# Seven routed batches in one row table, with their expert tiles run in two phases

## What was changed

All seven routed batches share one table in HBM and one output buffer, with 35 tiles at most (28 full ones and 7 for the remainders). The first phase stands behind batch 4 and runs 13 tiles that are full with certainty, since the 2,560 picks of five batches make 20 tiles and at most 7 of them are lost to the experts' remainders. The second phase runs the other 22 behind batch 6. All gathers stand behind the last of the 35 tiles. The zeroing of the regions' ends is done once, for the second phase. Finding a row's place in the output takes more VectorE instructions, and is done once. The orders of all engines and the places and numbers of the unread products of TensorE (FILL) are new.

```diff
 WARM = 18
 FILL = {
-    ('k', 0, 0): 6, ('xT', 2, 0): 17, ('k', 2, 0): 7, ('mT', 0, 2): 11, ('mT', 0, 3): 2,
-    ('x2T', 4, 0): 5, ('PV', 6, 6): 3, ('B', 7, 10): 1, ('td', 0, 13): 5, ('tg', 0, 15): 1,
-    ('td', 1, 5): 7, ('dd', 7, 0): 6, ('dd', 7, 7): 3,
+    ('k', 0, 0): 9, ('k', 1, 0): 12, ('A', 0, 0): 6, ('mT', 0, 1): 2, ('x2T', 7, 0): 14,
+    ('rt', 7, 0): 3, ('dg', 7, 5): 4, ('dd', 7, 7): 10,
 }
...
-GROUPS = ((0, 1, 2, 3, 4), (5, 6))
+
+GROUPS = ((0, 1, 2, 3, 4, 5, 6),)
+PHASES = (4, 6)
 
 DENSE = (7,)
 TOP = 2
-TILES = [TOP * S * len(g) // P + NE - 1 for g in GROUPS]
+ROUTED = len(GROUPS[0])
+AT_MOST = TOP * S * ROUTED // P + NE - 1
+FULL_FIRST = TOP * S * (PHASES[0] + 1) // P - (NE - 1)
+TILES = [FULL_FIRST, AT_MOST - FULL_FIRST]
+LAST_OF = [PHASES[0], ROUTED - 1]
+
+SPARE = NE - 1
 MOST = max(len(g) for g in GROUPS)
 PER_EXPERT = MOST * S // P
 STRIDE = MOST * S + P
...
-    "ys1.0-1 gx1.8 ys1.2 gx1.9-10 ys1.3 gx1.11 dx0 gx1.12 ys1.4-5 gx1.13 ys1.6 dx1 ys1.7 gx1.14 ys1.8-9 dx2 "
-    "ys1.10 dx3 ys1.11-13 dx4 ys1.14 dx5 dx6 dx7"
...
+    "mX6 mL6 tr0.0-1 gx0.0-7 ys0.0 mX7 gx0.8 ys0.1-2 gx0.9 mL7 gx0.10 ys0.3 gx0.11 ys0.4 gx0.12 ys0.5 zr0 zf0 "
+    "ys0.6-7 tr1.0-2 gx1.0-2 ys0.8-10 gx1.3-5 ys0.11 gx1.6-7 ys0.12 ys1.0 gx1.8 ys1.1-2 gx1.9-10 ys1.3-4 "
+    "gx1.11-12 ys1.5 gx1.13-14 ys1.6-7 gx1.15-16 ys1.8-10 gx1.17 ys1.11 gx1.18-19 ys1.12 gx1.20 ys1.13-14 gx1.21 "
+    "ys1.15-21 dx0 dx1 dx2 dx3 dx4 dx5 dx6 dx7"
...
-    "os6.2-7 ms7 res5 res6 mb5 rw5 sc5.0-1 rw6 os7.0-1 sc5.2-3 sc6.0 os7.2 sc6.1-3 os7.3-6 gb0.0-3 gb1.0-3 gb2.0 "
-    "os7.7 gb2.1-3 gb3.0-3 res7 gb4.0-3 gb5.0-3 gb6.0-3"
...
+    "sc3.2 os5.7 sc3.3 os6.0-1 mb4 res5 rw4 sc4.0-3 os6.2-7 ms7 mb5 rw5 sc5.0-3 res6 rw6 sc6.0-3 os7.0-7 res7 "
+    "gb0.0-3 gb1.0-3 gb2.0-3 gb3.0-3 gb4.0-3 gb5.0-3 gb6.0-3"
...
-    "da7.5 dc7.4 da7.6 cb6 da7.7 dc7.5-7"
...
+    "top4 res5 ad4 sr4 tab0 am7.10-12 o6.2-4 am7.13-14 o6.5 am7.15 o6.6-7 top5 ta0.0-1 ad5 oS6 ta0.2 sr5 res6 "
+    "ta0.3-6 top6 ta0.7 sr6 ta0.8 ad6 tab1 ta0.9 ga0 o7.0-1 ta0.10-11 o7.2-3 ta0.12 ta1.0 o7.4 ta1.1-12 o7.5 "
+    "ta1.13-14 o7.6 ta1.15-16 o7.7 ta1.17-19 oS7 ta1.20-21 res7 top7 da7.0 sr7 da7.1 we7 cb0 da7.2 dc7.0-1 cb1 "
+    "da7.3 dc7.2 da7.4 cb2 da7.5 dc7.3-4 da7.6 cb3 dc7.5 da7.7 dc7.6 cb4 dc7.7 cb5 cb6"
 )
...
-    "td1.12@7 dg7.0@2 tT1.14@0 td1.13@6 dg7.1@5 td1.14@3 dd7.0@4 dg7.2@7 dg7.3@1 dd7.1@6 dg7.4@0 dd7.2@2 dd7.3@3 "
-    "dg7.5@5 dg7.6@4 dd7.4@7 dg7.7@6 dd7.5@1 dd7.6@0 dd7.7@2"
...
+    "tT1.19@1 tg1.20@4 td1.18@5 tg1.21@0 wo7@2 tT1.20@3 td1.19@6 tT1.21@1 td1.20@7 td1.21@5 x2T7@4 rt7@0 dg7.0@3 "
+    "dg7.1@6 dg7.2@1 dd7.0@7 dd7.1@2 dg7.3@5 dg7.4@4 dd7.2@0 dg7.5@3 dd7.3@6 dg7.6@1 dd7.4@7 dg7.7@2 dd7.5@5 "
+    "dd7.6@0 dd7.7@4"
...
-                        last = GROUPS[b][-1]
+                        last = LAST_OF[b]
                         for par in range(2):
                             sp.wait_ge(scattered[par], 16 * TOP * TT * len(range(par, last + 1, 2)))
                             stand_alone(sp)
-                        sp.wait_ge(tails_cleared[b], 16 * NE)
-                        stand_alone(sp)
-                        sp.wait_ge(pad_cleared, 16 * len(GROUPS))
-                        stand_alone(sp)
+                        if b:
+                            sp.wait_ge(tails_cleared[0], 16 * NE)
+                            stand_alone(sp)
+                            sp.wait_ge(pad_cleared, 16)
+                            stand_alone(sp)
                     wait(sp, ready["tx"], n - NX + 1)
-                    sp.dma_start(xg[n % NX][:, :], xs_d[b][bass.ds(rows[b, k], P), :]).then_inc(xg_loaded[n % NX], 16)
+                    sp.dma_start(xg[n % NX][:, :], xs_d[bass.ds(rows[b, k], P), :]).then_inc(xg_loaded[n % NX], 16)
                 if stage == "ys":
                     n = tile_number(b, k)
                     sp.wait_ge(drained["td"], n + 1)
                     stand_alone(sp)
-                    sp.dma_start(ys_d[b][P * k:P * (k + 1), :], y_sb[n % NY][:, :]).then_inc(y_stored[n % NY], 16)
+                    sp.dma_start(ys_d[P * n:P * (n + 1), :], y_sb[n % NY][:, :]).then_inc(y_stored[n % NY], 16)
...
                 if stage == "gb":
-                    g, r, t = group_of(b), k // TT, k % TT
+                    r, t = k // TT, k % TT
                     if k == 0:
-                        pool.wait_ge(back_known, g + 1)
-                        stand_alone(pool)
-                        if b == GROUPS[g][0]:
-                            done = FIRST_TILE[g] + TILES[g]
+                        if b == 0:
+                            pool.wait_ge(back_known, 1)
+                            stand_alone(pool)
                             for n in range(NY):
-                                pool.wait_ge(y_stored[n], 16 * len(range(n, done, NY)))
+                                pool.wait_ge(y_stored[n], 16 * len(range(n, AT_MOST, NY)))
                                 stand_alone(pool)
                         wait(pool, out_done, TT * (b - 1))
                     nc.gpsimd.indirect_dma_start(
-                        yk[b % 2][:, r, t, :], None, ys_d[g][0:P * TILES[g], :],
+                        yk[b % 2][:, r, t, :], None, ys_d,
                         bass.IndirectOffsetOnAxis(ap=back_i[:, b, r, t:t + 1], axis=0)).then_inc(gathered[b % 2], 16)
 
...
                 if stage == "tab":
-                    words, step = WORDS[b], NTABSTEP * b
+                    words, step, first = WORDS[b], NTABSTEP * b, b == 0
                     j = words * PACK
                     dve.wait_ge(tab_step, step + 1)
                     wait(dve, pack_known, b)
-                    wait(dve, back_known, b)
-                    nc.vector.tensor_tensor(zrow_f[:, :], cnt[:, :], region, ALU.add).then_inc(tab_step, 1)
+                    if first:
+                        nc.vector.memset(taken[:, :], 0.0).then_inc(taken_set, 1)
+                    else:
+                        nc.vector.tensor_tensor(zrow_f[:, :], cnt[:, :], region, ALU.add).then_inc(taken_set, 1)
+
                     nc.vector.tensor_tensor(passed[:, :, :], cnt[:, :].unsqueeze(2).to_broadcast([P, NE, PER_EXPERT]),
-                                            full.unsqueeze(1).to_broadcast([P, NE, PER_EXPERT]), ALU.is_gt).then_inc(tab_step, 1)
+                                            (filled if first else full).unsqueeze(1).to_broadcast([P, NE, PER_EXPERT]), ALU.is_gt)\
+                        .then_inc(tab_step, 1)
+                    dve.wait_ge(taken_set, b + 1)
+                    dve.wait_ge(tab_step, step + 2)
+                    if not first:
+                        nc.vector.tensor_copy(zrow_i[0][:, :], zrow_f[:, :]).then_inc(zrow_known, 1)
+                    nc.vector.tensor_reduce(ntile[:, :], passed[:, :, :], AX.X, ALU.add).then_inc(tab_step, 1)
                     dve.wait_ge(tab_step, step + 3)
-                    nc.vector.tensor_copy(zrow_i[b][:, :], zrow_f[:, :]).then_inc(zrow_known, 1)
-                    nc.vector.tensor_reduce(ntile[:, :], passed[:, :, :], AX.X, ALU.add).then_inc(tab_step, 1)
-                    dve.wait_ge(tab_step, step + 4)
-                    nc.vector.tensor_tensor(sums[:, :, :], tri, ntile[:, :].unsqueeze(1).to_broadcast([P, NE, NE]), ALU.mult)\
+
+                    nc.vector.tensor_tensor(left[:, :], ntile[:, :], taken[:, 0:NE], ALU.add).then_inc(left_known, 1)
+                    nc.vector.tensor_tensor(steps[:, :], ntile[:, :], taken[:, 1:NE + 1], ALU.add).then_inc(tab_step, 1)
+                    dve.wait_ge(left_known, b + 1)
+                    nc.vector.tensor_tensor(sums[:, :, :], tri, left[:, :].unsqueeze(1).to_broadcast([P, NE, NE]), ALU.mult)\
                         .then_inc(tab_step, 1)
...
+                    if first:
+
+                        nc.vector.tensor_tensor(begins[:, :], upto[:, :], left[:, :], ALU.subtract).then_inc(taken_step, 1)
+                        nc.vector.tensor_scalar(ends[:, :], upto[:, :], float(TILES[0]), None, ALU.min).then_inc(taken_step, 1)
+                        dve.wait_ge(taken_step, 2)
+                        dve.wait_ge(tab_known, 1)
+                        nc.vector.scalar_tensor_tensor(out=taken[:, 0:NE], in0=begins[:, :], scalar=float(TILES[0]), in1=ends[:, :],
+                                                       op0=ALU.min, op1=ALU.subtract).then_inc(taken_step, 1)
+                        dve.wait_ge(taken_step, 3)
                 if stage == "ga":
...
+                    picks = is_rank[:, 0:ROUTED, :, :, :].rearrange("p b r t e -> p (b r t) e")
+                    places = row_f[:, 0:ROUTED, :, :].rearrange("p b r t -> p (b r t)")
+                    dve.wait_ge(tab_step, 2 * NTABSTEP)
+                    nc.vector.tensor_tensor(begun[:, 0:NE], upto[:, :], left[:, :], ALU.subtract).then_inc(back_step, 1)
+                    nc.vector.scalar_tensor_tensor(out=move[:, 0, :], in0=begins[:, :], scalar=float(P), in1=region,
```

(93 more changed lines are left out.)

## The computation

```python
x = x + _L0_attn_ref(_layernorm(x), Wq, Wk, Wv, Wo)
...
logits = hs @ router_gate.T
probs = softmax(logits)
topk_scores, topk_idx = jax.lax.top_k(probs, 2)
topk_scores = topk_scores / sum(topk_scores)
for e in range(8):
    m = (sorted_ids == e)[:, None]
    inter = inter + where(m, x, 0) @ expert_gate_up[e]
h = up * silu(gate)
for e in range(8):
    out_rows = out_rows + where(m, h, 0) @ expert_down[e]
out = zeros_like(hs).at[token_slots].add(out_rows * scores_sorted[:, None])
x = x + out
```

## The kernel as it stood

| | us |
|---|---|
| median of three runs | 372.89 (372.07 to 374.77) |
| the profiled execution | 373.19, of which its span is 371.1 |
| PE busy, of the span | 348.5 (94%) |
| PE busy in 210 to 240 of the span | 25.4 of 30 |
| PE busy in 240 to 336 | 93.9 of 96 |
| PE busy in 336 to 371.1 | 29.2 of 35.1 |
| last add on VectorE, start of a run of six in 2.82 us | 365.79 |

### Profiler output for the unedited kernel

How to read it: one execution, slowest core, us unless ns; L and a number is a source line. 1 busy time by engine, 2 the same in 40 slices (tenths; PEclk the granted TensorE clock), 3 DMA queues, 4 the chain that set the end, 5 groups by cost and what they waited for, 6 DMA issues and landing times.

```text
span 371.1 us, 9660 instructions
## 1 busy us (share of the span) xinstructions
PE 348.5 (94%) x3024; PEld 314.0 (85%) x3024; DVE 256.5 (69%) x752; ACT 177.3 (48%) x433; POOL 214.9 (58%) x468
## 2 busy tenths in 40 slices
PE   3998999999999999999999997799999999998995
PEld 3876889999999999999999996598977889677783
DVE  4637988888567786799867687774872334457676
ACT  3463563455364653533455552168555664545210
POOL 6343358838786758657778888641382114787170
PEclk9999999999999999999999999999999999999999
DMA  8476999967390076647247214225265353776232
GB/s 250 77 163 168 237 277 203 209 153 202 121 171 12 21 171 108 123 104 189 64 53 162 66 59 172 72 87 166 91 200 186 116 156 99 207 239 184 98 103 95
DMA packets 45553, 52.29 MB, mean 141 GB/s; under 512 B 5016, under 2 KB 38552, under 8 KB 45336
## 3 DMA queue, kind: packets, MB, share of 16 engines
q1 hardware_dynamic: 42528, 43.55, 46.8%
q0 software_dynamic: 2688, 7.34, 6.5%
q10 hardware_dynamic: 288, 0.79, 1.0%
HBM read 30.36 MB, written 21.30 MB: 139 GB/s over the span
## 4 chain that ended last, share of the span: by engine, by line
PE 54%; POOL 21%; issue 8%; DVE 8%; DMA 6%; SPq 2%; POOLq 0%; ACT 0%; DVEq 0%
PE bank L1199 12%; PE bank L1073 9%; PE bank L1274 6%; POOL raw L805 5%; POOL xs_d L790 4%; POOL fold L756 3%; PE bank L1286 3%; PE bank L1156 3%; PE bank L1245 3%; POOL fold L761 2%; POOL o_sb L765 2%; POOL fold L758 2%; PE bank L1125 2%; PE bank L1186 2%; PE bank L1111 2%
## 5 line engine op out<-in xcount | busy, mean ns | idle before, releaser
L1199 PE MATMUL bank<-VB,PT 128*128 128x68 f32 x768 | 93.9, 275 | 1.1 <-DVE oblk L881 1.1
L1199 PEld LDWEIGHTS bank<-VB,PT 128*128 128x128 f32 x768 | 89.8, 192 | 1.6 <-DVE oblk L881 1.3
L673 ACT ACTIVATE PT<-bank 128x384 f32<-128x384 f32 x128 | 57.0, 490 | 59.2 <-PE bank L1189 56.1
L871 DVE TENSOR_REDUCE nmax<-bank 128x12 f32<-128x384 f32 x128 | 64.6, 550 | 9.5 <-PE bank L1159 9.2
L756 POOL TENSOR_TENSOR fold<-oblk 128x128 f32<-128x128 f32 x64 | 29.6, 462 | 41.6 <-DVE oblk L881 36.8
L1274 PE MATMUL bank<-wgu_sb,xgt 128*128 x168 | 43.1, 387 | 1.2 <-DVE oblk L881 0.7
L881 DVE TENSOR_TENSOR oblk<-bank,linv 128x384 f32<-128x384 f32 x64 | 35.7, 557 | 6.9 <-POOL o_sb L765 4.9
L1156 PE MATMUL bank<-KS,QS 96*128 96x256 bf16 x128 | 35.1, 274 | 2.6 <-DMA KS<-parts_d 1.7
L878 DVE RECIPROCAL linv<-bank 128x24 f32<-128x24 f32 x64 | 19.4, 303 | 25.7 <-PE bank L1199 25.4
L805 POOL DMA_INDIRECT raw<-ys_d,back_i x28 | 27.3, 977 | 16.8 <-issue 8.6
L1186 PE MATMUL bank<-QS,KS 120*128 120x256 bf16 x128 | 35.0, 274 | 0.6 <-issue 0.3
(11 more groups left out here) (173 smaller groups left out, 880.0 us busy)
## 6 DMA issues: line engine op xcount, KB each, us to landing
parts_d<-parts SPq DMA_DIRECT2D x14, 384.0 KB, 3.6
KS<-parts_d SPq DMA_DIRECT2D x42, 128.0 KB, 5.6
xg<-xs_d SPq DMA_DIRECT2D x42, 128.0 KB, 2.2
ys_d<-y_all SPq DMA_DIRECT2D x42, 128.0 KB, 2.1
QS<-parts_d SPq DMA_DIRECT2D x7, 384.0 KB, 4.6
xs_d<-zeros SPq DMA_DIRECT2D x18, 128.0 KB, 6.2
x_all<-x SPq DMA_DIRECT2D x8, 256.0 KB, 6.1
wgu_sb<-wgu SPq DMA_DIRECT2D x8, 256.0 KB, 6.7
```

The lines of the kernel that those rows point to most:

```text
L673: nc.scalar.activation(PT[u % NPT][:, k % 2, :], bank[BANK["B", b, k]][:, 0:SC], ACT.Exp, scale=SCALE)\
L871: nc.vector.tensor_reduce(nmax[b % 2][:, 0:NC_, k], bank[BANK["A", b, k]][:, 0:SC] .rearrange("p (c s) -> p c s", s=BS), AX.X, ALU.max, ne ...
L1199: last = pe.matmul(o[:, at:at + PW], PT[u % NPT][:, n, src:src + P], v[:, t, 2 * k + n, :], start=True, stop=True)
```

## Measured

The kernel now needs 1.2% more time.

The kernel became slower: 378.84 us (376.3 to 382.06, ten runs) beside 374.5 us (372.07 to 375.77) for the kernel before, ratio 1.0122 with a 95% interval of 1.0075 to 1.0169. The forecast was 371.0, and the range 365 to 377. The profiled execution, which is not among the ten, took 375.36 us, of which its span is 373.6; it is 3.5 us shorter than the median, so the trace shows less than the typical loss. The granted clock over the whole span was 0.975 in it and 0.958 to 0.967 in every other execution on record.

What follows compares the result with a forecast made beforehand. TensorE was taken to bound the tile stretch: last tile at 346.6 - 15.5 - 5.5 - 3 = 322.5, plus 4.5, 27 x 1.25 and the final adds and store, 368.6; mixing waits make span 369.2, time 371.0 us, range 365 to 377.

Steps and rivals of the forecast that it cites:

- the tiles saved paying for the gathers exposed: Whole kernel: seven tiles fewer, about 15.5 us, pay for 28 gathers behind the last tile instead of eight; little left.
- about 5.5 us of batch 7's work: TensorE: batch 7's turning, routing and two dense gate products go behind the last tile, which ends about 5.5 us earlier.
- a fuller stretch ahead of the tiles: From 210 to 240, together with fewer unread products: may take some 3 us more off the last tile's end.
- The price of a tile: TensorE between 240 and 336: busy times over tile counts give about 2.2 us a tile, 15.5 us for seven.
- The gathers were sized: Behind the last tile: 4.5 us to the first gather, 27 x 1.25 us to the last start, 360.8.
- The dense work: Behind the last tile: about 21 us of dense work hides under the gathers.
- the last tile (326.8 for 322.5): End of the last tile: 346.6 - 15.5 - 5.5, about 325.5, less some 3 us: 322.5.
- the 0.5 to 1 us set aside for mixing: Tail: a gather pair waiting for mixed outputs of two batches earlier should add 0.5 to 1 us.
- The rival that was named: Between tiles: place computation, second table and zeroing idle TensorE 6 us, time 378 us; slower by over 1% had 0.24.

## Looking back

### Why the prediction was wrong

The forecast was 371.0 us, the tiles saved paying for the gathers exposed with a little left. Measured were 378.84 us, 1.2% more than before.

**What made the kernel slower.** The gathers exposed cost more than the tiles saved, and a new stall took what the new orders gave back. In the kernel before, leaving out seven of the 42 tiles takes 11.9 us off (ratio 0.968), and putting all 28 gathers behind the last tile adds 18.1 us (1.048); both together make 383.44 us beside 375.21 (1.022). The two effects together, in the old orders, thus lose 8.2 us. With the stall, the new orders win back under half of that (1.022 to 1.012), without it all of it (0.997), among other things by moving about 5.5 us of batch 7's work behind the last tile, where it hides under the gathers. But they also scatter batch 0 some 45 us later (139 to 152 for 95 to 104), into the time when the operand loads fill the DMA engines (a share of 0.97 to 1.06 in 152 to 160), and ScalarE waits 5.0 us for a buffer that this scatter reads. With one more buffer for the second layer norm and nothing else changed, the kernel after takes 374.54 us, ratio 0.997 (0.993 to 1.001) to the kernel before, for 1.012 (1.008 to 1.017) with the wait; the traced spans differ by less, 370.9 for 373.6. So the wait and what hangs on it is the 1.2%: without it the change is worth nothing measurable either way.

**The step that failed: no wait ahead of the tiles.** The prediction counted on about 3 us from a fuller stretch ahead of the tiles and put the waits that the new orders bring there at nothing in its sum. The trace after shows TensorE idle for 4.6 us at 158 to 163, and 12 value products behind it in 2.80 us, which take 1.34 us in the same chain of waits at the full clock; the granted clock is 0.57 in 160 to 165. A delay there reaches the end in the traces: when 20 unread products were put behind the wait, the last tiles started 5.2 us later and the span was 5.3 us longer (the ratio rose from 1.012 to 1.018 only, with overlapping intervals). The warning could be read in the full orders: in GpSimd's old order the scatter of batch 0 stands amid the folds of batch 1, in the new one amid those of batch 3, and the norm of batch 2 needs its buffer. The clock was at the full 2.4 GHz up to 160 and at the half level, 1.2 GHz, behind the idle time. The Trainium skill (TensorE: Matmul & The Clock Gate, Part 1: The HAM clock gate) says that the throttled clock is the default and that activity lifts it; the trace agrees, with 0.50 in 162 to 166 and 1.00 again from 168 on. How much of the loss is the clock and how much the wait stays open. With 20 unread products run inside the wait the ratio was 1.006 (1.002 to 1.010), which overlaps with that of the kernel after; there the half clock came behind the value products instead (0.60 and 0.55 in 166 to 170), and TensorE reached the score products that follow at 166.47 for 166.49.

**The price of a tile was mis-sized.** The prediction divided the busy times of four groups by their tiles and got 2.2 us a tile, 15.5 us for seven. Seven tiles left out gave 10.9 us at the last tile and 11.55 us of TensorE's busy time, 1.65 us a tile. The busy times of neighbouring groups overlap, since a product begins before the one ahead of it has ended: in the trace before, two gate products start at 334.70 and last 0.59 us, and the products that turn the next tile start at 335.13. The chain of waits of the kernel before, in the full stretch at 304 to 307 (start us, us), gives the price without overlap:

```profile
305.05 0.87 PE bank L1274 x4
305.91 0.43 PE bank L1286 x2
306.34 0.22 PE bank L1265 x2
306.56 0.11 PE bank L1279
```

A tile is 0.87 + 0.43 + 0.22 + 0.11 = 1.63 us, and seven are 11.4 us. The Trainium skill (Perfetto Trace Analysis, Identifying the Most-Contended Engine) says that the busy share of matmuls is not a good measure of how close a kernel is to roofline, since they are pipelined, and points, among others, to the time of the weight loads. The trace agrees that busy time misleads, with 2.2 us for 1.63; the same groups' weight loads come to 29.5/42 + 14.3/42 + 10.1/40 + 6.0/42, about 1.44 us a tile.

**The gathers were sized nearly right.** Forecast were 4.5 us from the last tile to the first gather, 1.25 us between gathers and 7.8 us from the last one to the end. Measured were 3.2 (326.8 to 330.0), 1.30 (35.03/27) and 8.6, together 0.8 us more. The dense work hid under them, as forecast; no wait of a gather for the mixing shows.

**How the sum came out.** The span was forecast at 369.2 and is 373.6 in the trace: +4.3 for the last tile (326.8 for 322.5), -1.3, +1.3 and +0.8 in the tail, and the 0.5 to 1 us set aside for mixing not needed. In the last tile's time the tile price (some 4 us too good) and the stall add (with the third buffer the last tile ends at 324.7, 2.1 us earlier). Together that is over 6 us, so the new orders must have won some 2 us more than the 3 that were counted on; this is a difference, and no run shows it by itself. That the traced execution missed by 4.4 us only is thus in part luck. The median lies 3.5 us above the traced execution, and no trace shows where those go. The granted clock over the span was lower in the other executions, 0.958 to 0.967 for 0.975, so they spent more time at the half clock; some of that may lie in the tail, where TensorE has little to do (0.76 in 350 to 373.6 of the trace).

**The rival that was named came in part.** The second table, the place computation and the zeroing were to starve TensorE for 6 us and make 378 us. In the chain of waits of the kernel after, TensorE stands 1.75 us at the start of the second phase. The profile names nothing that it waits for; VectorE works on the table and the places at that time (262.9 to 272.0):

```profile
268.54 1.75 issue
270.29 1.99 PE bank L1316 x8
```

Over 240 to 280 TensorE is idle for 5.0 us, where the kernel before has 0.9; the rest are waits for GpSimd's folds (1.3 us), for a norm (1.9) and smaller ones. In the timeline with the third buffer the same wait is 1.62 us, and the eight products behind it take 3.54 us for 1.99, with the granted clock at 0.68 in 265 to 270, where the trace of the kernel after has 1.00:

```profile
266.54 3.54 PE L1316 MATMUL bank<-wgu_sb,xgt 128*128 x8 [1.62 <-issue]
```

Whether the longer executions of the kernel after lose time in this way is not shown.

### What to carry to other kernels

Price a unit of pipelined TensorE work by its steps in the chain of waits of a full stretch, not by busy time over count: here 1.63 us for 2.2. Merging two groups to save padding also merges their barriers; put the work that was overlapped with the first group (20 gathers, 18 us) against the padding saved (7 tiles, 12 us) before anything else. And where a change comes with new orders, follow each transfer that moved to the buffer it holds and to the next writer of that buffer.

### What was not expected of the hardware

A gather of 128 rows costs GpSimd nearly the same whether TensorE is busy or nearly idle: the last eight of the kernel before start 1.25 us apart among its dense work, and when 28 of them run behind the last tile the mean is 1.29 to 1.30 us, with most still 1.25 us apart. Of the twelve scatters of 128 rows that the kernel after issues at 139 to 200, the fastest landed in 2.5 us and the slowest in 6.7; the one that held the buffer took 7.23 us from its start, while operand loads held the DMA engines at a share of 1.05.
